# Attention and quantised FFN on one core: split query placement, one mask product per score bank, and new orders in the steps and at the end

**Profiler page.** One profiled execution on the slowest core, in us unless ns is written; L12 is line 12 of the kernel. 1 busy time (PEld: TensorE's weight loads), 2 busy tenths in 40 slices (PEclk: granted clock), 3 DMA queues, 4 the chain that ended last, 5 costly groups with the idle time before them and its releaser, 6 DMA issues.

```text
span 851.4 us, 23731 instructions
## 1 busy us (share of the span) xinstructions
PE 771.7 (91%) x8390; PEld 652.4 (77%) x8390; DVE 635.0 (75%) x1392; ACT 628.7 (74%) x1733; POOL 573.3 (67%) x527
## 2 busy tenths in 40 slices
PE   4899899898999999999999999999999998999882
PEld 3678788686888777878878877888888877888771
DVE  6757577575788778777778777777778767777885
ACT  4688588585778777877778777887778767787772
POOL 4467656785766878677786878677786868576403
PEclk9999999999999999999999999999999999999995
DMA  7246444464444445455544454455554345354300
GB/s 256 54 111 147 96 92 119 98 151 101 98 96 111 115 115 117 101 119 119 115 101 107 110 120 111 103 116 119 118 121 97 98 115 115 77 113 96 81 1 25
DMA packets 56996, 91.02 MB, mean 107 GB/s; under 512 B 12592, under 2 KB 19248, under 8 KB 56880
## 3 DMA queue, kind: packets, MB, share of 16 engines
q1 hardware_dynamic: 53808, 79.02, 40.2%
q0 software_dynamic: 3072, 10.49, 5.0%
HBM read 16.06 MB, written 2.10 MB: 21 GB/s over the span
## 4 chain that ended last, share of the span: by engine, by line
PE 53%; POOL 13%; issue 9%; DMA 8%; DVE 7%; SPq 5%; ACT 5%; ACTq 0%; POOLq 0%; DVEq 0%
PE x_bank L619 15%; PE t_bank L730 9%; PE o_bank L746 8%; PE s_bank L715 8%; PE s_bank L716 6%; DMA qT<-wv 5%; POOL wv L488 4%; PE s_bank L717 3%; SPq L338 3%; ACT prob L1015 2%; DMA swp<-raw 2%; PE t_bank L619 2%; PE ot_bank L794 2%; SPq L312 1%; POOL raw L450 1%
## 5 line engine op out<-in xcount | busy, mean ns | idle before, releaser
L1015 ACT ACTIVATE prob<-s_bank,neg_max 128x384 f32<-128x384 f32 (+3 forms) x512 | 266.5, 530 | 89.0 <-DVE neg_max L1347 88.8
L1347 DVE TENSOR_REDUCE neg_max<-s_bank 128x1 f32<-128x384 f32 (+3 forms) x352 | 216.9, 635 | 94.5 <-PE s_bank L717 92.0
L1336 DVE SCALAR_TENSOR_TENSOR probT<-t_bank,probT 128x512 f16<-128x512 f32 x320 | 215.8, 683 | 27.6 <-ACT probT L1027 24.4
L1027 ACT ACTIVATE probT<-t_bank 128x512 f16<-128x512 f32 x320 | 189.7, 600 | 59.3 <-PE t_bank L730 53.8
L715 PE MATMUL s_bank<-kT,qT 128*128 128x384 f32 (+3 forms) x512 | 195.7, 384 | 25.3 <-DMA qT<-wv 23.0
L730 PE MATMUL t_bank<-ident,prob 128*128 128x128 f32 x1280 | 199.2, 278 | 11.3 <-ACT prob L1015 9.2
L716 PE MATMUL s_bank<-kT,qT 128*128 128x384 f32 (+3 forms) x512 | 166.8, 326 | 0.0
L488 POOL TENSOR_TENSOR wv<-raw,wv 128x512 fp32r<-128x512 f32 x62 | 79.4, 1281 | 123.7 <-ACT wv L983 123.7
L730 PEld LDWEIGHTS t_bank<-ident,prob 128*128 128x128 f32 x1280 | 136.4, 141 | 20.7 <-ACT prob L1015 13.6
L746 PE MATMUL o_bank<-value,probT 128*128 128x64 f16 x3840 | 141.0, 194 | 0.0
L746 PEld LDWEIGHTS o_bank<-value,probT 128*128 128x128 f16 x3840 | 132.5, 99 | 2.3
(11 more groups left out here) (121 smaller groups left out, 975.2 us busy)
## 6 DMA issues: line engine op xcount, KB each, us to landing
qT<-wv SPq DMA_DIRECT2D x248, 128.0 KB, 2.3
swp<-raw SPq DMA_DIRECT2D x320, 64.0 KB, 2.4
kT<-key_pair SPq DMA_DIRECT2D x128, 128.0 KB, 2.4
wg_raw<-in_w_group POOLq DMA_DIRECT2D x16, 384.0 KB, 4.8
wg_raw<-in_w_group POOLq DMA_DIRECT2D x16, 256.0 KB, 4.5
resid<-in_x SPq DMA_DIRECT2D x4, 512.0 KB, 7.9
out<-resid SPq DMA_DIRECT2D x16, 128.0 KB, 2.0
wo_stage<-in_w_out SPq DMA_DIRECT2D x4, 256.0 KB, 3.0
```

The source lines that it names most:

```text
L1015: nc.scalar.activation(prob[:, slot:slot + blocks, h, :], s_bank[G % SCORE_BANKS][:, at * n:(at + 1) * n].rearrange("p (k n) -> p k n", n= ...
L1027: nc.scalar.activation(turned_half[B % TURNED][HI], t_bank[B % TURN_BANKS][:, :], ACT.Copy, scale=PROB_SCALE).then_inc(probT_hi, 1)
L1336: nc.vector.scalar_tensor_tensor(out=turned_half[B % TURNED][LO], in0=t_bank[B % TURN_BANKS][:, :], scalar=PROB_SCALE, in1=turned_half[B % ...
L1347: nc.vector.tensor_reduce(neg_max[:, s % 2, u:u + len(heads)], s_bank[G % SCORE_BANKS][:, 0:len(heads) * n].rearrange("p (h n) -> p h n", ...
```

**Timings so far.**

| what | value |
|---|---|
| median of 3 runs | 855.2 us (850.78 to 858.17) |
| profiled execution | 853.25 us, span 851.4 us |
| TensorE matmul busy | 771.7 us (91%) |
| VectorE busy | 635.0 us (75%) |
| ScalarE busy | 628.7 us (74%) |
| GpSimd busy | 573.3 us (67%) |
| granted TensorE clock, mean | 0.979 |

**Task.**

```python
def attn(x, Wq, Wk, Wv, Wo):
    q = (x @ Wq).reshape(b, s, H, D).transpose(0, 2, 1, 3)
    k = (x @ Wk).reshape(b, s, KVH, D).transpose(0, 2, 1, 3)
    v = (x @ Wv).reshape(b, s, KVH, D).transpose(0, 2, 1, 3)
    q, k = apply_rope(q, pos), apply_rope(k, pos)
    k, v = jnp.repeat(k, g, axis=1), jnp.repeat(v, g, axis=1)
    scores = jnp.einsum('bhqd,bhkd->bhqk', q, k) / jnp.sqrt(D)
    scores = jnp.where(causal[None, None], scores, jnp.finfo(x.dtype).min)
    out = jnp.einsum('bhqk,bhkd->bhqd', jax.nn.softmax(scores, axis=-1), v)
    return out.transpose(0, 2, 1, 3).reshape(b, s, H * D) @ Wo

def ffn(x, weight, w_scale, bias):
    scale = jnp.maximum(jnp.max(jnp.abs(x), axis=-1, keepdims=True), 1e-7) / 127.0
    q = jnp.clip(jnp.round(x / scale), -128, 127).astype(jnp.int8)
    acc = jnp.einsum('bsk,nk->bsn', q, weight, preferred_element_type=jnp.int32)
    return (acc.astype(jnp.float32) * scale * w_scale[:, 0] + bias).astype(jnp.float16)

x = x + attn(layernorm(x), Wq, Wk, Wv, Wo)
x = x + ffn(layernorm(x), weight, w_scale, bias)
```

**Modification.**

- SyncE: the two transfers of the high halves of a pair of heads are issued once the high half is there, the two of the low halves once the low half is there. Before, all four were issued after the low half, high and low in turn.
- TensorE: the mask of all heads of a bank is added by one product with a broadcast mask and a strided output, so 11 mask products in a step and not 16; `start` is set for the first head of a bank alone. `turn_quant` stands ahead of `scores(s, 7)`.
- GpSimd: `keep_low(s + 1, 1)` stands ahead of `rotate_keys_sum` and of the normalisations of finished tiles.
- ScalarE: `exponentials(s, 1, 3)` stands ahead of `keep_high(s + 1, 0)`, and one `keep_wo` stands earlier.
- VectorE: `keep_quant` stands ahead of `maxima(s, 7)`.
- After the last step: tile 13 is normalised by ScalarE and not by GpSimd, scales are made for two tiles at once, VectorE does the second rounding step of tiles 13 to 15, and VectorE's order interleaves the tiles.

```diff
--- before.py
+++ after.py
@@ -41,6 +41,7 @@
 WO_CHUNKS = HEADS * HEAD_DIM // (2 * P)
 LOOP_TILES = TOK_TILES - Q_TILES
 LAST_TILE = TOK_TILES - 1
+ACT_TILE = LOOP_TILES + 1
 ROOT_BITS = float(0x5F3759DF)
 NEWTON = 3
 CHAIN_OPS = 2 + 4 * NEWTON
@@ -192,6 +193,7 @@
         amax_done, in_scale_done, in_inv_done = sem("amax_done"), sem("in_scale_done"), sem("in_inv_done")
         q_rounded, q_ready, q_turned, qT_kept = sem("q_rounded"), sem("q_ready"), sem("q_turned"), sem("qT_kept")
         ffn_done, product_scaled, biased, out_ready = sem("ffn_done"), sem("product_scaled"), sem("biased"), sem("out_ready")
+        act_xn_done, dve_whole = sem("act_xn_done"), sem("dve_whole")
         last_biased, last_ready, stored = sem("last_biased"), sem("last_ready"), sem("stored")
 
         block = ctx.enter_context(nc.Block())
@@ -327,16 +329,18 @@
             def place_queries(s, j):
                 if not inside(s):
                     return
-                sp.wait_ge(lo_kept, tile_no(s, j) + 1)
                 if s == 1:
                     sp.wait_ge(q_placed[1 - j], 64)
                     sp.wait_ge(q_placed[j], 64)
                 q_hi, q_lo = query_parts(s, j)
+                sp.wait_ge(hi_kept, tile_no(s, j) + 1)
                 for a in range(2):
-                    h = 2 * j + a
-                    rows = slice(64 * a, 64 * a + 64)
-                    sp.dma_start(qT[s % 2][0:64, h, :].bitcast(f32), q_hi[rows, :].bitcast(f32)).then_inc(q_placed[j], 16)
-                    sp.dma_start(qT[s % 2][64:128, h, :].bitcast(f32), q_lo[rows, :].bitcast(f32)).then_inc(q_placed[j], 16)
+                    sp.dma_start(qT[s % 2][0:64, 2 * j + a, :].bitcast(f32),
+                                 q_hi[64 * a:64 * a + 64, :].bitcast(f32)).then_inc(q_placed[j], 16)
+                sp.wait_ge(lo_kept, tile_no(s, j) + 1)
+                for a in range(2):
+                    sp.dma_start(qT[s % 2][64:128, 2 * j + a, :].bitcast(f32),
+                                 q_lo[64 * a:64 * a + 64, :].bitcast(f32)).then_inc(q_placed[j], 16)
 
             def store_tile(f):
                 if f is None:
@@ -572,18 +576,18 @@
                 rotate_sum(s + 1, 1)
                 rotate_keys_first(s + 2)
                 rotate_keys_second(s + 2)
-                rotate_keys_sum(s + 2)
                 if s % 2 == 1:
                     keep_wo_low(s + 1)
                     keep_wo_low(s + 2)
                 done_rstd(s)
-                for f in normalised_tiles(s):
-                    normalise_done(f)
                 for f in biased_tiles(s):
                     add_bias(f)
                     add_residual(f)
+                keep_low(s + 1, 1)
+                rotate_keys_sum(s + 2)
+                for f in normalised_tiles(s):
+                    normalise_done(f)
                 scale_inputs(scaled_tiles(s))
-                keep_low(s + 1, 1)
                 keep_keys_low(s + 2)
                 split_group_weights(s + 3)
                 load_group_weights(s + 5)
@@ -591,8 +595,8 @@
                 rotate_first(s + 2, 0)
                 rotate_sum(s + 2, 0)
 
-            for f in range(LOOP_TILES, LAST_TILE):
-                normalise_done(f)
+            normalise_done(LOOP_TILES)
+            normalise_done(LOOP_TILES + 2)
             for f in range(LOOP_TILES, LAST_TILE):
                 add_bias(f)
                 add_residual(f)
@@ -712,10 +716,11 @@
                         pe.wait_ge(q_placed[j], s * 64 + 64)
                 for at, h in enumerate(heads):
                     bank, q = s_bank[G % SCORE_BANKS][:, at * n:(at + 1) * n], qT[s % 2][:, h, i * P:(i + 1) * P]
-                    nc.tensor.matmul(bank, q, kT[s % 2][:, HI, 0:n], start=True, stop=False)
-                    nc.tensor.matmul(bank, q, kT[s % 2][:, LO, 0:n], start=False, stop=False)
-                    last = nc.tensor.matmul(bank[:, i * P:n], ident_b[:, :], mask[:, :], start=False, stop=True)
-                last.then_inc(scores_done, 1)
+                    nc.tensor.matmul(bank, q, kT[s % 2][:, HI, 0:n], start=(at == 0), stop=False, skip_group_check=True)
+                    nc.tensor.matmul(bank, q, kT[s % 2][:, LO, 0:n], start=False, stop=False, skip_group_check=True)
+                diagonals = s_bank[G % SCORE_BANKS][:, 0:len(heads) * n].rearrange("p (h n) -> p h n", n=n)[:, :, i * P:n]
+                nc.tensor.matmul(diagonals, ident_b[:, :], mask[:, :].unsqueeze(1).broadcast_to([P, len(heads), P]),
+                                 start=False, stop=True, skip_group_check=True).then_inc(scores_done, 1)
 
             def turn(s, t):
                 if not inside(s):
@@ -759,7 +764,10 @@
             def turn_quant(f):
                 if f is None:
                     return
-                pe.wait_ge(q_ready, f + 1)
+                if f <= LOOP_TILES:
+                    pe.wait_ge(q_ready, f + 1)
+                else:
+                    pe.wait_ge(dve_whole, f - LOOP_TILES)
                 bank = ot_bank if f < LOOP_TILES else t_bank[f % TURN_BANKS]
                 if f < LOOP_TILES:
                     take_ot_bank(qT_kept, f + 1)
@@ -857,8 +865,8 @@
                 attend(s, 0)
                 turn(s, 2)
                 out_product(s - 1, 3)
+                turn_quant(done_tile(s))
                 scores(s, 7)
-                turn_quant(done_tile(s))
                 turn(s, 3)
                 scores(s, 8)
                 ffn_product(done_tile(s))
@@ -995,6 +1003,13 @@
                 act.wait_ge(in_inv_done, f + 1)
                 nc.scalar.activation(q_magic(f), done_xn(f), ACT.Identity, bias=magic[:, 0:1],
                                      scale=in_inv[:, f:f + 1]).then_inc(q_rounded, 1)
+
+            def normalise_done(f):
+
+                act.wait_ge(mean_off_done, 4)
+                act.wait_ge(out_ready, f % LOOP_TILES + 1)
+                nc.scalar.activation(done_xn(f), resid[:, token_tile(f), :], ACT.Identity,
+                                     bias=mean_off[:, f:f + 1], scale=rstd[:, f:f + 1]).then_inc(act_xn_done, 1)
 
             def to_whole(f):
                 if f is None:
@@ -1115,8 +1130,8 @@
                 exponentials(s, 1, 1)
                 keep_probT(s, 0)
                 exponentials(s, 1, 2)
+                exponentials(s, 1, 3)
                 keep_high(s + 1, 0)
-                exponentials(s, 1, 3)
                 keep_oT(s - 1, 3)
                 keep_raw_keys(s + 2)
                 if s % 2 == 1:
@@ -1125,6 +1140,8 @@
                 keep_probT(s, 2)
                 exponentials(s, 2, 0)
                 exponentials(s, 2, 1)
+                if s % 2 == 1:
+                    keep_wo(s + 2)
                 exponentials(s, 2, 2)
                 keep_probT(s, 3)
                 keep_probT(s, 4)
@@ -1141,22 +1158,22 @@
                 exponentials(s, 3, 3)
                 keep_probT(s, 7)
                 keep_high_keys(s + 2)
-                if s % 2 == 1:
-                    keep_wo(s + 2)
                 keep_probT(s, 8)
                 round_tile(done_tile(s + 1))
                 keep_probT(s, 9)
                 to_whole(done_tile(s + 1))
                 if s == STEPS:
+                    normalise_done(ACT_TILE)
                     root(4, slice(LAST_TILE, TOK_TILES))
                 keep_oT(s, 2)
                 keep_raw(s + 2, 1)
                 for h in range(GROUP_HEADS):
                     exponentials(s + 1, 0, h)
 
-            for f in range(LOOP_TILES, TOK_TILES):
+            round_tile(LOOP_TILES)
+            to_whole(LOOP_TILES)
+            for f in range(LOOP_TILES + 1, TOK_TILES):
                 round_tile(f)
-                to_whole(f)
 
 
         @block.vector
@@ -1406,8 +1423,10 @@
             def absolute_maximum(f):
                 if f == LAST_TILE:
                     dve.wait_ge(last_xn_done, 1)
+                elif f == ACT_TILE:
+                    dve.wait_ge(act_xn_done, 1)
                 else:
-                    dve.wait_ge(xn_done, f + 1)
+                    dve.wait_ge(xn_done, f + 1 if f < ACT_TILE else f)
                 nc.vector.tensor_reduce(in_scale[:, f:f + 1], done_xn(f), AX.X, ALU.max,
                                         apply_absolute_value=True).then_inc(amax_done, 1)
 
@@ -1434,12 +1453,18 @@
                 nc.vector.scalar_tensor_tensor(out=scaled(f), in0=bank[:, 0:EMB], scalar=in_scale[:, f:f + 1],
                                                in1=fscale[:, :], op0=ALU.mult, op1=ALU.mult).then_inc(product_scaled, 1)
 
-            def scale_input(f):
-
-                dve.wait_ge(amax_done, f + 1)
-                nc.vector.tensor_scalar(in_scale[:, f:f + 1], in_scale[:, f:f + 1], QUANT_EPS, 1.0 / QUANT_MAX,
-                                        ALU.max, ALU.mult).then_inc(in_scale_done, 1)
-                invert_scales((f,))
+            def scale_inputs(tiles):
+
+                dve.wait_ge(amax_done, tiles[-1] + 1)
```

(32 more changed lines are left out.)

**Forecast.** The prediction took TensorE, with one regular gap, to bound the repeated steps. It summed 855.2 - 13 - 2 - 4 = 836 us and predicted 837 us, with 828 to 848 holding it 8 times in 10.

**After the run.** New time over old: 0.9443, so faster.

| | median us | runs |
|---|---|---|
| kernel before | 856.14 | 850.78 to 858.17 (4 runs) |
| changed kernel | 807.81 | 805.85 to 809.36 (4 runs) |

The ratio is 0.9443, 95% interval 0.9395 to 0.9492: 48 us less, where 18 were forecast.

What follows compares the result with a forecast made beforehand.

Steps and rivals of the forecast that it cites:

- a shorter way of the queries to their place: In the steps: high halves issued while GpSimd still works, last issue about 1.28 us earlier; counted as -13 us.
- merged masks: In the steps: five fewer mask products per step, roughly 0.07 us each step, -2 us in 32 steps.
- the end: Tiles 13 to 15: their 3.3 us loops overlap, GpSimd's 1.4 us a tile then bounds; -4 us.
- the other orders: ScalarE's and the second turn's new places in the steps: cost nothing that the rows show; no term in the sum.
- this ceiling: In the steps: at most 23 us can come back, TensorE's idle time on the last placement in the whole run.
- the term put at nothing: ScalarE's and the second turn's new places, said to cost nothing that the rows show.
- regular gap of 0.7 us: TensorE's idle time on the placement, 23.0 us, taken as a mean over 32 steps.
- its chain: At a step's start: ScalarE's rounded half, GpSimd's low half (1.29 us), four SyncE issues, last placement (3.38 us), scores.
- key sum ahead of the low half: On GpSimd in even steps: the key sum (1.28 us) would no longer stand ahead of the low half.
- The forecast way to a slower kernel: Odd steps: pair 0's later high half and residual work delay the low half; half a microsecond per step, 868 us.

**Why the prediction was wrong.**

**The direction was right, the size was not.** Forecast were 837 us (828 to 848) against 855; measured were 807.8 against 856.1. The forecast had 13 us from a shorter way of the queries to their place, 2 from merged masks, 4 from the end, and nothing from the other orders. It also said that at most 23 us could come back in the steps. Two steps of it failed: this ceiling, and the term put at nothing.

**The main cause is the move that was counted as nothing.** The prediction said that ScalarE's new places cost nothing that the rows show, and did not ask what they might save. The kernel before with only `keep_wo` moved (ScalarE's rounding of the output weights, placed earlier in the odd steps) took 836.6 us against 853.1 (ratio 0.9796, 0.9731 to 0.9862): the largest single part of the gain, and nearly the whole amount that had been forecast for the full change. In steps 1, 3 and 5 of the kernel before, GpSimd waited 6.54 us for that rounding (19.6 us in all), and the low half of the next queries stood behind the wait, though its own input was ready. TensorE then idled 4.0 us ahead of the next step's scores. TensorE's waits name only the placement there; the cause stands among GpSimd's waits. The prediction spread the 23.0 us of idle time over 32 steps as a regular gap of 0.7 us, while 12 of them were three gaps of 4.0 us with a cause of their own. The wait line had said so: 16 times, a mean of 1.4 us, a longest of 4.0. The prediction also read its chain from 415 to 475 us, where no output weights are left to split.

**The ceiling of 23 us was no ceiling.** It was the idle time before the first scores alone; in all, TensorE idled 45.1 us in the steps. The 31 steps became 44.2 us shorter, 32.8 of them idle time, at three places in the step: 20 us before the first scores (23.0 to 3.0), 7.9 before the turn of a block (8.6 to 0.7), 6.4 before the FFN product (8.5 to 2.1), less small changes elsewhere. The other 11.4 us were busy time, from the clock and the masks for the most part.

**The idle time had also cost clock.** With the three gaps of 4.0 us the granted clock was 0.50 (1.2 GHz) for 6.8, 3.4 and 3.4 us, and once more for 3.4 us after a gap of 1.9 us late in the run. From one score product of 512 columns to the next it took up to 0.57 us there, against 0.32 us at full clock. With `keep_wo` moved alone none of these stretches was left in the steps, and TensorE's busy time for the same products fell by 7.5 us beside the 12.4 us of idle time. Half the busy time of the three stretches, an estimate of their cost, is 6.0 us; the fourth makes the rest, and its own gap was still 1.5 us long with `keep_wo` moved, so its absence is not shown to be the work of that move. The Trainium skill, in "TensorE: Matmul & The Clock Gate", section "HAM oscillation — how this bites in real kernels", describes a stage that starts cold because the wait for its transfer let the clock fall; this trace agrees for the first gap, in which the clock was at 0.50 before the scores began, while in the other two it fell 1.2 us after they had begun. The prediction had no term for the clock.

**Early issue and GpSimd's order: real in the traces, and near the term.** With the four placements together again the kernel took 813.0 us (ratio 0.9527, changed kernel 0.9443) and its steps 5.1 us more; with GpSimd's old order 811.2 us (0.9517) and 6.4 us more, mostly in the steps that normalise, 1.8 of it in one step with 3.4 us at half clock. The prediction's key sum ahead of the low half (1.28 us in even steps) did lie on the chain of waits of the kernel before, in six steps; with the old order put back in the changed kernel no loss could be found in even steps without a half clock. Together the two parts give 11.5 us, near the 13 us of the forecast; the times alone hardly separate them from the changed kernel, the traces' steps do.

**The masks were undersized more than twofold.** The forecast took 0.07 us for a mask product less 0.05 for its columns, and counted 0.07 us in a step, 2 us in all; its own figures give 0.10 us for five products. The merge saves about 0.07 us in each of three banks, 0.24 us in an undisturbed step. With a mask product for each head the kernel took 813.2 us (ratio 0.9524) and its 31 steps 4.9 us more. In a bank of two heads the saving shows on the product behind the mask: from its start to the next start it is 0.21 us, against 0.12 us behind another score product. But it is 0.21 us as well behind a bf16 product of 256 columns, so shortness alone does not explain it; why is open. The Trainium skill, in "TensorE: Matmul & The Clock Gate", section "LDWEIGHTS (loading the stationary operand)", gives a load time that goes by the columns alone, by which 128 columns take an estimated 107 ns; the trace is near it for the bf16 mask (97 ns), while the float32 queries took 190 ns, and the measurement decides.

**Orders around the exponentials and the quantised tile.** The FFN tile's turn on TensorE and its evacuation on VectorE, both put back, cost 4.0 us in the steps (812.2 us, ratio 0.953, 0.9513 to 0.9547), though the prediction gave them nothing. The other ScalarE order, the rounding of the first pair's high half put back ahead of an exponential, cost no more than the noise (808.3 us): the wait before the turn of a block rose from 0.7 to 8.6 us, all idle time together by 4.7 us, and the steps grew by 1.1 us. The wait had mostly moved inside the step: the placement's wait fell from 3.0 to 1.3 us, and the output projection's weight loads waited 0.7 us for VectorE in place of 3.3.

**The end** was right in kind: 3.0 us less from the first scores of step 31 to the end, against 4 forecast. The maxima and scales come in pairs, and GpSimd's additions finish last of the engines' work. No run undid the end alone; the changed kernel and four of the five kernels that kept its end took 42.1 to 42.6 us from the first score product of step 31 (the fifth, with a stretch of half clock there, 44.0), and the two with the old end 45.5 and 46.0.

Undone or done one at a time, in the 31 steps of the traces, the parts give 17.0 (output weights, steps 1 to 6), 6.4 (GpSimd's order), 5.1 (early issue), 4.9 (masks), 4.0 (quantised tile) and 1.1 us (exponential): 38.5 of 44.2. That the parts add up is assumed; what is left was not pursued, and each figure comes from one execution. The forecast way to a slower kernel, later low halves in odd steps, did not occur: the wait on the placement nearly vanished. Its 868 us does not follow from half a microsecond a step either: in 32 steps that gives 871, in the odd steps alone 863.

**What to carry to other kernels.**

When a wait's longest is well over its mean (here 4.0 against 1.4 us), open those few places before the regular ones: an unrelated instruction ahead in an in-order engine may hold the input back, and moving its producer on another engine can be worth more than any shortening of the regular chain. Count idle time at every place of the step and the granted clock after the long gaps, not only the last wait of the chain. Idle time that comes back need not be time lost, since another wait of the same step can shrink by as much; so undo the part and measure.

**What was new about the hardware.**

- TensorE's granted clock halved with each of three single gaps of 4.0 us, though TensorE was 97 to 99% busy between them, and stayed at 0.50 for 3.4 to 6.8 us; an estimate of their cost is 6.0 us of busy time beside the 12 us of idle time. In the steps of these traces gaps of 1.2 to 1.5 us passed without it, gaps of 1.9 and 2.2 us brought 3.4 us of half clock, and once it came after two gaps of 0.7 and 0.6 us in a row.
- Merging the bf16 mask products of a bank into one saved about 0.07 us in the bank, whether one product was saved or three. The float32 score product behind a mask product of 128 columns, or behind an FFN product of 256, took 0.21 us to the next start, behind another score product 0.12 us.
- A return of 4.7 us of TensorE idle time lengthened the steps by 1.1 us only. Part of what it replaced were waits of weight loads that had counted as busy time of the product ahead.
